# The projection weight prepared half by half, its lower part on GpSimd

**Trace summary.** The page is one execution under the profiler, slowest core; times in us unless marked ns, Lnnn a source line. Parts: engine busy times, 40 slices in busy tenths (PEclk is TensorE's granted clock), DMA queues, the critical chain, the costliest instruction groups (busy, mean ns, idle before and its releaser), DMA issues.

```text
span 168.3 us, 2207 instructions
## 1 busy us (share of the span) xinstructions
PE 161.3 (96%) x704; PEld 133.8 (79%) x704; DVE 121.1 (72%) x153; ACT 96.4 (57%) x220; POOL 55.8 (33%) x70
## 2 busy tenths in 40 slices
PE   7889999999599999999999999999999999999993
PEld 2889997777489887888888888888888888888883
DVE  3489989899979979994599368954793469026442
ACT  2154699999374996688925985298809810410000
POOL 3000019499993096042602360063206050000000
PEclk9999999999999999999999999999999999999999
DMA  5999999999682669703990099304910294013043
GB/s 165 235 246 245 267 214 217 225 227 237 217 274 110 249 174 278 300 0 112 240 395 4 30 249 353 123 4 140 324 37 0 79 251 173 0 59 128 1 180 134
DMA packets 31340, 29.01 MB, mean 172 GB/s; under 512 B 1728, under 2 KB 22496, under 8 KB 31328
## 3 DMA queue, kind: packets, MB, share of 16 engines
q1 hardware_dynamic: 30256, 28.07, 61.5%
q10 hardware_dynamic: 1008, 0.79, 1.6%
q0 software_dynamic: 64, 0.00, 0.0%
HBM read 20.47 MB, written 8.39 MB: 171 GB/s over the span
## 4 chain that ended last, share of the span: by engine, by line
PE 58%; ACT 17%; DVE 15%; issue 4%; DVEq 0%
PE out_ps L669 25%; PE hid_ps L638 11%; PE hid_ps L644 11%; PE hid_ps L652 11%; ACT xT L315 7%; DVE xT L418 5%; ACT junk L322 4%; ACT hid L364 2%; DVE x_res L522 2%; DVE x_sum L433 2%; ACT hid L367 2%; ACT w_hi L357 1%; DVE wT L528 1%; DVE x_res L515 1%; ACT hid_ps L343 1%
## 5 line engine op out<-in xcount | busy, mean ns | idle before, releaser
L287 POOL TENSOR_TENSOR x_lo<-xT,x_cut 128x256 fp32r<-128x256 f32 x48 | 40.1, 869 | 58.1 <-DVE x_cut L485 50.4
L669 PE MATMUL out_ps<-wT_lo,hid 128*128 128x512 f32 (+1 forms) x144 | 50.8, 363 | 0.0
L669 PE MATMUL out_ps<-wT_hi,hid 128*128 128x512 f32 (+1 forms) x144 | 50.7, 362 | 0.0
L508 DVE SCALAR_TENSOR_TENSOR x_res<-out_ps,x_res 128x512 f32<-128x512 f32 x31 | 21.1, 687 | 31.9 <-PE out_ps L669 31.9
L315 ACT ACTIVATE xT<-xT,coef,q_scale 128x256 f32<-128x256 f32 x64 | 33.5, 594 | 6.1 <-DVE coef L435 5.9
L418 DVE STREAM_TRANSPOSE xT<-x_in 128x1024 f32<-128x1024 f32 x15 | 30.4, 2035 | 0.7 <-PE hid_ps L682 0.7
L669 PEld LDWEIGHTS out_ps<-wT_lo,hid 128*128 128x128 f32 x144 | 27.2, 189 | 4.6 <-DVE wT_lo L534 0.4
L669 PEld LDWEIGHTS out_ps<-wT_hi,hid 128*128 128x128 f32 x144 | 27.2, 189 | 4.2
L343 ACT ACTIVATE hid_ps<-hid_ps 128x512 f32<-128x512 f32 x24 | 13.4, 570 | 28.1 <-PE hid_ps L644 28.1
L322 ACT ACTIVATE junk<-xT,q_emb 128x256 bf16<-128x256 f32 x44 | 21.8, 497 | 6.0 <-DVE xT L418 6.0
L644 PE MATMUL hid_ps<-x_lo,w_lo 128*128 128x512 f32 x96 | 22.9, 390 | 1.7 <-POOL x_lo L287 1.7
(11 more groups left out here) (51 smaller groups left out, 124.4 us busy)
## 6 DMA issues: line engine op xcount, KB each, us to landing
x_res<-in_x SPq DMA_DIRECT2D x8, 1024.0 KB, 6.8
out<-x_res SPq DMA_DIRECT2D x31, 256.0 KB, 2.2
x_in<-in_x SPq DMA_DIRECT2D x20, 256.0 KB, 5.1
x_in<-in_x SPq DMA_DIRECT2D x20, 128.0 KB, 5.3
w_sb<-in_L_cond_W SPq DMA_DIRECT2D x5, 256.0 KB, 6.0
x_res<-in_L_ffn_weight SPq DMA_DIRECT2D x4, 256.0 KB, 5.7
x_res<-in_L_ffn_rram_variation SPq DMA_DIRECT2D x4, 256.0 KB, 7.0
w_sb<-in_L_cond_W ACTq DMA_DIRECT2D x1, 256.0 KB, 2.8
```

The source lines that it names most:

```text
L287: nc.gpsimd.tensor_tensor(x_lo[:, s, k, cols], xT[:, s, k, cols], x_cut[:, n % 2, k], ALU.subtract).then_inc(s_x_lo, 1)
L508: nc.vector.scalar_tensor_tensor(tile, out_ps[c][:], SC_X, tile, ALU.mult, ALU.add).then_inc(s_out, 1)
L669: mm = nc.tensor.matmul(bank[:, cols], hid[:, b % 2, k, c * P:(c + 1) * P], w[:, k, cols], start=(k == 0 and w is wT_lo), stop=(k == KD - ...
```

**Timings so far.**

| | before |
|---|---|
| median of 3 runs | 171.38 us (170.91 to 172.73) |
| profiled execution, its own time | 170.11 us |
| span of the profiled execution | 168.3 us |
| TensorE matmuls (PE) busy | 161.3 us (96%) |
| VectorE (DVE) busy | 121.1 us (72%) |
| ScalarE (ACT) busy | 96.4 us (57%) |
| GpSimd (POOL) busy | 55.8 us (33%) |

**Task.**

```python
# x: 16 batches x 256 tokens x 512; weight and rram: 512 x 512
q_emb = relu(cond @ W3 + b3)
h = relu(((n * x + sum_over_tokens(x)) * q_emb[:, None, :]) @ W2 + b2)
x_q = where(h > 0.33, 0.5, where(h < -0.33, -0.5, 0))
w_q = where(weight > 0.2, 0.6, where(weight < -0.2, -0.6, 0))
out = x + einsum('bsd,od->bso', x_q, w_q + rram)
```

**Patch.** Each half of the weight is transposed directly behind its own sum and no longer behind both sums. The comparison of `weight` therefore no longer writes its scratch into `wT`, but into the third buffer of `x_res`, whose load of block 0 now waits for both sums. The lower part of the weight goes from VectorE (two instructions of 1024 elements per partition) to GpSimd (eight of 256), behind the lower parts of batches 4 and 5, which are made in two pieces of 512 elements each in place of four of 256.

```diff
-        w_below = wT[:].rearrange("p j n -> p (j n)").rearrange("p (n f) -> p n f", f=FQ)
+        w_below = blocks_view(slice(2 * TILES, 3 * TILES))
...
+            sp.wait_ge(s_wsum, 2)
             load_res(0)
-            sp.wait_ge(s_wsum, 2)
             load_res(1)
...
+            def split_early(n):
+                s, cols = slot_of(n)
+                pool.wait_ge(s_cut, n - FIRST + 1)
+                for k in PAIRS:
+                    nc.gpsimd.tensor_tensor(x_lo[:, s, k, cols], xT[:, s, k, cols], x_cut[:, n % 2, k],
+                                            ALU.subtract).then_inc(s_x_lo, 2)
...
-            split(4)
-            split(5)
+            split_early(4)
+            split_early(5)
+            for h, cols in enumerate(COLS):
+                pool.wait_ge(s_whi, h + 1)
+                for j in range(KD):
+                    nc.gpsimd.tensor_tensor(wT_lo[:, j, cols], wT[:, j, cols], wT_hi[:, j, cols].bitcast(F32),
+                                            ALU.subtract).then_inc(s_wlo, 1)
             for k in range(KD):
                 pool.wait_ge(s_w2_lo, k + 1)
...
             def transpose_weight(h):
                 rows = slice(h * OB // 2, (h + 1) * OB // 2)
-                dve.wait_ge(s_wsum, 2)
+                dve.wait_ge(s_wsum, h + 1)
...
-            def lower_weight(h):
-                cols = COLS[h]
-                dve.wait_ge(s_whi, h + 1)
-                nc.vector.tensor_tensor(wT_lo[:, :, cols], wT[:, :, cols], wT_hi[:, :, cols].bitcast(F32),
-                                        ALU.subtract).then_inc(s_wlo, 1)
...
             sum_weight(0)
+            transpose_weight(0)
             compare_weight(1)
             sum_weight(1)
-            transpose_weight(0)
             transpose_weight(1)
-            lower_weight(0)
-            lower_weight(1)
...
             def project(b, c, bank, cols):
-                pe.wait_ge(s_wlo, 1 if cols == COLS[0] else 2)
+                pe.wait_ge(s_wlo, KD if cols == COLS[0] else 2 * KD)
```

**Outcome.** New time over old: 0.988, so faster.

The changed kernel takes 169.37 us (median of 6 executions), the kernel before 171.17 us: a ratio of 0.988 with a 95% interval of 0.984 to 0.993, so about 2.0 us faster (1.2 to 2.8). One slow execution of each kernel (172.06 and 174.25 us) is in these medians and left out of the ratio. The profiled executions, both at a granted clock of 1.00, took 168.58 and 170.11 us; their spans are 166.7 and 168.3 us.

The account below looks back on a forecast made before the run. TensorE, busy 161.3 of 168.3 us, sets the end, so only its waits can be gained: about 2.1 us at most, of which some 0.5 us remains. Predicted 170.9 us, range 170.0 to 172.2 us.

Parts of the forecast that it names:

- the two waits of TensorE: Block 2's lower passes start 1.71 us late behind GpSimd's lower parts; VectorE's lower weight holds the projection 0.39 us.
- 0.5 us of them would be gained: At the projection, some 0.5 us remains of the at most 2.1 us, because the second half waits for its own chain.
- the statement that the trace shows next to no wait behind the two: TensorE behind the projection's start: next to no wait, so about 2.1 us is the most that can be gained.
- the size of the weight's pieces on GpSimd: Lower weight on GpSimd: the second half's four pieces take 0.8 to 0.95 us each.
- the start of the projection's second half: Projection: second half's weight pieces end between 51.3 and 51.9 us; the old second half began near 52.1 us.
- The second transpose: Weight chain: the second sum and transpose end near 47.0 us, and the cast of 1.05 us near 48.1 us.
- That start: Projection: the first half's four weight pieces on GpSimd end near 47.5 us, 0.7 us before the old start.
- The lower parts: GpSimd, ahead of block 2's lower passes: lower parts end near 43.3 us, 0.9 us earlier.
- larger pieces add little: Lower parts on GpSimd: fewer, larger pieces add little to the 0.9 us by which these end earlier.
- The strongest way to the other side: GpSimd keeps 1.35 us in all eight weight pieces: second half begins near 54 us, kernel takes about 173.2 us.
- The weight differences: GpSimd, behind the lower weight: the weight differences end some 7 us later, long before their pass.

**Why the prediction was wrong.**

The prediction was 170.9 us (170.0 to 172.2) and the kernel takes 169.37 us. It named the two waits of TensorE rightly, 1.71 us for the lower parts and 0.39 us for the lower weight, and forecast that 0.5 us of them would be gained. Counted from TensorE's f32 product of block 1, which starts ahead of everything that the change moves (at 25.04 us in the profile before, at 24.65 us in the profile after), 0.72 us was gained there: the projection starts 22.45 us behind that product, and 23.17 us before. Another 0.52 us was gained behind them, at block 3, where the prediction had counted nothing.

The main cause of the gain: the first half of the lower weight and the lower parts of batches 4 and 5 were two chains that ended at the same time for the projection. In the kernel before the lower passes end at about 48.2 us, and VectorE's lower weight at 48.15 us:

```profile
46.91 1.24 DVE L534 TENSOR_TENSOR wT_lo<-wT,wT_hi 128x1024 fp32r<-128x1024 f32 x1
```

Only order and move together shorten both. With the transpose between the sums GpSimd gets 2 us free of collisions, so with small pieces the lower parts take 8.85 us in place of 10.78; and GpSimd takes up the first half of the weight while VectorE still works on the second. These two parts without the larger pieces measured 0.990 of the kernel before (0.988 to 0.993), against 0.988 with them; the new order alone measured 1.001, and the move alone 1.001.

Two steps failed. The larger is the statement that the trace shows next to no wait behind the two, by which this term was put at nothing. The upper passes of block 3 waited for VectorE's threshold: in the kernel before they start 4.03 us behind the third passes (63.25 and 67.28 us), in the changed kernel 3.62 us (62.15 and 65.77 us). With 2.5 us of subtractions gone from VectorE and its transposes of batches 6 and 7 4.1 us earlier, the threshold comes in time, which gains 0.40 us; the stretch from these passes to the lower ones is 0.12 us shorter as well (3.63 in place of 3.75 us). The waits listing had shown 0.2 us there; the rows show 0.4.

The smaller is the size of the weight's pieces on GpSimd, and with it the start of the projection's second half. The prediction put them at 0.80 to 0.95 us, from a mean of 0.95 us over eight pieces of the weight differences. That mean mixed two kinds: the narrow timeline of GpSimd in the kernel before shows 0.74 us beside VectorE's transposes and 1.72 us beside VectorE's subtraction, which the change itself removes.

```profile
46.33 0.74 POOL L295 TENSOR_TENSOR w_df<-w_hi,w_lo 128x256 fp32r<-128x256 f32 x1
47.04 1.72 POOL L295 TENSOR_TENSOR w_df<-w_hi,w_lo 128x256 fp32r<-128x256 f32 x1
48.72 0.73 POOL L295 TENSOR_TENSOR w_df<-w_hi,w_lo 128x256 fp32r<-128x256 f32 x1
```

In the changed kernel all pieces of the second half stand beside transposes and take 0.74 or 0.75 us. The second transpose ended nearly as forecast: at 46.46 us, which with the 0.39 us added is 46.85 us in the times of the profile before (forecast: 47.0). So the second half was ready at 50.46 us, 50.85 us in those times (forecast: 51.3 to 51.9), ahead of the end of the first half's matmuls near 51.0 us, and the start of the projection alone counted: 0.72 us and not 0.5.

That start came out as forecast, 47.10 us, or 47.49 in the times of the profile before (forecast: 47.5), but by luck. The lower parts ended earlier than forecast (41.20 us, or 41.59, against 43.3), and GpSimd then stood idle for 2.83 us until ScalarE's cast of the first half, a wait that the prediction did not have.

That larger pieces add little was right for the time, for another reason than was given. With them the lower parts end 16.55 us behind block 1's product, and 17.65 us with small pieces and the same order and move; that half as many pieces lose fewer turns against VectorE fits this, but was not shown by itself. VectorE's second cut is held longer, 1.76 against 1.22 us, so the upper passes start 0.8 us later (14.14 us behind that product against 13.35), and then the cast of the weight, not the lower parts, sets when GpSimd goes on. Alone the larger pieces made the kernel slower by 1.7% (0.9 to 2.6).

The strongest way to the other side, 1.35 us in all eight weight pieces, did not come: 0.92 us in the first, 0.74 to 0.75 us in the other seven. The weight differences ended 4.6 us later and not some 7, without effect.

The medians differ by 1.8 us, of which the waits explain 1.24. With both terms right the prediction, taken from the 171.38 us that it had for the kernel before, would have come to 170.1 us. A part of the rest is probably the clock: of the 14 executions of the kernel before that were compared with the kernel with order and move, nine had a granted clock of 1.00 (spans 168.0 to 168.7 us) and five of 0.99 (169.0 to 170.3 us); of the other's eight, seven were at 1.00 (166.9 to 167.3 us). At a clock of 1.00 the mean spans are 168.3 and 167.0 us. In the kernel with the move alone a wait of 2.09 us at the same place, ahead of the lower passes, was followed by a clock of 0.57 in a stretch of 3 us. That this wait is what lowers the clock in the kernel before was not traced, and is inferred.

**What to carry to other kernels.**

Ask which chains end at the same wait before counting on one of them: here two ended within 0.1 us, and each remedy alone gave nothing (1.001), both together 1%. A mean duration of a group is no rate where its instructions have different neighbours; read single rows, and ask which neighbours the change takes away. A wait removed may return, joined to the next one: in the profile of the larger pieces alone, the 1.7 us ahead of the lower passes were gone and one wait of 3.2 us was left, which then also cost the clock, 2.6 us. And compare two traces from an instruction that the change cannot have moved: 0.39 of the 1.63 us between these two profiles stood there before the change acted.

**What the runs showed of the hardware.**

GpSimd and VectorE hold each other up. A GpSimd subtraction of 256 columns took 0.73 us beside transposes and 1.72 us beside a VectorE instruction with two inputs in SBUF; one of 512 columns took 1.30 us beside a transpose and up to 2.25 us. VectorE loses too: a cut of 1024 columns took 0.69 us alone, 1.22 us beside pieces of 256 and 1.76 us beside pieces of 512. This agrees with the Trainium skill, page "SBUF — State Buffer", section "Who interferes with whom", by which a VectorE instruction with two SBUF inputs contends with a GpSimd instruction that reads SBUF, one in a two-port mode contends with GpSimd too, and there whoever issues second is blocked for the whole of the other's instruction.

A train of GpSimd instructions can keep a small VectorE instruction out until the train ends. In the profile of the kernel with large pieces, new order and the lower weight on VectorE, a product of 128 x 4 took 2.93 us and ended at 31.57 us, as GpSimd's train of eight ended (31.55 us); TensorE's upper passes of block 2 then waited 2.83 us. It differs from execution to execution: in the changed kernel the product took 0.26 us beside the same train, with the new order alone 0.80 us. VectorE's and GpSimd's timeline of that kernel:

```profile
28.64 2.93 DVE L480 TENSOR_TENSOR coef<-x_sum,q_emb 128x4 f32<-128x4 f32 x1
```

```profile
24.88 6.67 POOL L277 TENSOR_TENSOR w_lo<-w_sb,x_cut 128x256 fp32r<-128x256 f32 x8 [22.41 <-DVE x_cut L465]
```

The granted clock fell from 1.00 to 0.50, the lower of its two levels (1.2 in place of 2.4 GHz), in or behind single waits of TensorE of 3.23 us (larger pieces alone) and 3.75 us (larger pieces and the move, late transposes), and also behind one of 1.99 us (new order alone, in the stretch from 51 to 53 us) and one of 2.83 us (lower weight back on VectorE, in the stretch from 42 to 44 us). In a stretch behind one of 2.09 us (move alone) it was 0.57. It stayed at 1.00 behind the 1.71 us in the profile before and the 0.76 us in the profile after.
